# A graph layer and a mixture of experts on one core: x in 12 transfers, small inputs in one, last output half in blocks of 256, 128 and 128 columns

**Trace summary.** The page is one execution under the profiler, slowest core; times in us unless marked ns, Lnnn a source line. Parts: engine busy times, 40 slices in busy tenths (PEclk is TensorE's granted clock), DMA queues, the critical chain, the costliest instruction groups (busy, mean ns, idle before and its releaser), DMA issues.

```text
span 701.9 us, 7910 instructions
## 1 busy us (share of the span) xinstructions
PE 450.1 (64%) x3552; PEld 167.5 (24%) x3552; DVE 96.8 (14%) x239; ACT 53.0 (8%) x127; POOL 4.8 (1%) x10
## 2 busy tenths in 40 slices
PE   5999978991566665555456656555455556765475
PEld 3556645230112111121112111211112111211111
DVE  8905734100000000000000000000000000000000
ACT  3213411000000000000000000000000000000001
POOL 2000000000000000000000000000000000000000
PEclk9999995996777777778777777877777777787799
DMA  9999999999999999999999999999999999999996
GB/s 343 433 425 430 435 427 428 433 446 430 430 438 433 427 441 433 430 430 444 430 430 430 444 430 433 426 444 430 437 422 444 430 437 422 448 430 430 414 419 278
DMA packets 9546, 299.01 MB, mean 426 GB/s; under 512 B 1443, under 2 KB 1635, under 8 KB 2100
## 3 DMA queue, kind: packets, MB, share of 16 engines
q1 hardware_dynamic: 8976, 298.49, 98.9%
q10 hardware_dynamic: 518, 0.19, 0.1%
q0 software_dynamic: 32, 0.04, 0.0%
HBM read 298.32 MB, written 0.39 MB: 426 GB/s over the span
## 4 chain that ended last, share of the span: by engine, by line
DMA 63%; PE 32%; DVE 3%; issue 1%; SPq 1%; ACT 0%; DVEq 0%
DMA ring<-in_w 53%; PE bank L1058 20%; DMA ring<-in_gnn_w 6%; DMA ring<-in_w_end 4%; PE bank L830 3%; PE bank L1044 3%; PE bank L1020 2%; PE bank L833 2%; PE bank L957 1%; SPq L290 1%; PE bank L946 0%; PE bank L842 0%; DVE smx L636 0%; DVE ring L646 0%; DVE ring L638 0%
## 5 line engine op out<-in xcount | busy, mean ns | idle before, releaser
L1020 PE MATMUL bank<-ring,xT 128*32 128x512 f32 x1024 | 145.8, 733 | 101.7 <-DMA ring<-in_w 101.3
L1058 PE MATMUL bank<-ring,qk 128*32 128x512 f32 x960 | 137.7, 725 | 103.1 <-DMA ring<-in_w 102.3
L1020 PEld LDWEIGHTS bank<-ring,xT 128*32 128x32 f32 x1024 | 35.5, 132 | 210.4 <-DMA ring<-in_w 113.3
L1058 PEld LDWEIGHTS bank<-ring,qk 128*32 128x32 f32 x960 | 35.2, 130 | 193.1 <-issue 191.2
L830 PE MATMUL bank<-ring,qk 128*32 128x256 f32 (+1 forms) x384 | 42.5, 486 | 1.8 <-DMA ring<-in_gnn_w 1.0
L833 PE MATMUL bank<-ring,qk 128*32 128x256 f32 x192 | 42.5, 380 | 0.0
L787 DVE COPY qk<-bank 128x512 f32<-128x512 f32 x14 | 9.7, 691 | 233.9 <-PE bank L1032 233.9
L1044 PE MATMUL bank<-x_s,sc 128*96 128x512 f32 x62 | 34.1, 631 | 12.2 <-DVE x_s L798 11.4
L798 DVE COPY x_s<-bank 128x512 f32<-128x512 f32 x14 | 9.7, 691 | 225.1 <-PE bank L1058 225.1
L468 ACT ACTIVATE qk<-bank 128x512 f32<-128x512 f32 x16 | 9.6, 597 | 336.1 <-PE bank L1020 336.1
L830 PE MATMUL bank<-ring,xT 128*32 128x512 f32 (+1 forms) x288 | 33.3, 500 | 0.6 <-ACT xT L398 0.6
(11 more groups left out here) (190 smaller groups left out, 181.3 us busy)
## 6 DMA issues: line engine op xcount, KB each, us to landing
ring<-in_w SPq DMA_DIRECT2D x8, 4096.0 KB, 24.9
ring<-in_gnn_w SPq DMA_DIRECT2D x6, 2048.0 KB, 29.8
ring<-in_gnn_w SPq DMA_DIRECT2D x3, 4096.0 KB, 31.6
ring<-in_w SPq DMA_DIRECT2D x4, 2048.0 KB, 19.4
ring<-in_gnn_w SPq DMA_DIRECT2D x4, 1024.0 KB, 10.4
ring<-in_w SPq DMA_DIRECT2D x4, 1024.0 KB, 21.0
ring<-in_w_end SPq DMA_DIRECT2D x3, 1024.0 KB, 26.1
ring<-in_w_end SPq DMA_DIRECT2D x2, 512.0 KB, 26.1
```

The lines of the kernel that those rows point to most:

```text
L1020: last = mm(ps_h[SLOTS * j:SLOTS * (j + 1), :], xg[:, k, :], w[:, HALF * j:HALF * (j + 1)], start=(k == 0), stop=(k == W1C - 1))
L1058: last = mm(ps_y[d][SLOTS * j:SLOTS * (j + 1), :], h_T[:, P * c + SLOTS * j:P * c + SLOTS * (j + 1)], w[:, j, :], start=(c == 0), stop=(c ...
```

**Old kernel.**

| | before |
|---|---|
| median of three runs | 703.65 us (703.63 to 703.65) |
| profiled execution | 703.71 us |
| its span in the profile | 701.9 us |
| TensorE matmuls busy | 450.1 us, 64% |
| VectorE, ScalarE busy | 96.8 us, 53.0 us |
| mean DMA rate over the span | 426 GB/s |
| first of 40 slices of the span | 343 GB/s |
| last of 40 slices | 278 GB/s |
| DMA packets | 9546, of them 1443 under 512 B |
| queue of SyncE | 98.9% of the 16 engines' span |
| queue of ScalarE and its like (q10) | 518 packets, 0.19 MB, 0.1% |

**Computes.**

```python
x = x + gnn(layernorm(x), edges, edge_type, edge_type_weights, wq, bq, ..., wo, bo)
x = x + ffn(layernorm(x), gate_w, w1, w2)

def gnn(x, ...):
    q, k, v = x @ wq.T + bq, x @ wk.T + bk, x @ wv.T + bv
    q2, k2, v2 = (t @ w.T + b for t, w, b in ((q, wiq, biq), (k, wik, bik), (v, wiv, biv)))   # 16 heads of 64
    mask = build_mask(src, dst, softplus(edge_type_weights)[edge_type - 1])                   # 96 x 96, -inf without an edge
    attn = softmax(q2 @ k2.T / 8 + mask)
    return (attn @ v2) @ wo.T + bo

def ffn(x, gate_w, w1, w2):                    # 8 experts, top 2 of each token
    combine = softmax over the top 2 of x @ gate_w.T, else 0      # 96 x 8
    for e in range(8):
        h = relu(x @ w1[e].T)                  # 96 x 4096
        out += combine[:, e] * (h @ w2[e].T)   # w2[e]: 1024 x 4096
    return out
```

**Patch.** x is brought in by twelve transfers of eight rows, every fourth row of a block of 32: the eight of rows 0 to 63 are issued by SyncE ahead of the weights, the four of rows 64 to 95 by ScalarE ahead of its other inputs. The edge type weights (copied to every row on the host), the column biases and the gate weights become one array of 128 rows of 464 bytes, in one transfer. The last output half is cut into strips of 256, 128 and 128 columns; the pieces of w2 keep their sizes (three of 1 MB, of which two are the first strip's and one is the whole second strip, and two of 512 KB for the third strip), and a third PSUM bank and a second early store serve the added strip.

```diff
@@ -55,8 +55,8 @@
 LAYERS = 4
-STRIP = HALF // 2
-PIECES = ((0, 0, 2), (0, 2, 4), (1, 0, 2), (1, 2, 3), (1, 3, 4))
+STRIPS = ((0, 256), (256, 384), (384, 512))
+PIECES = ((0, 0, 2), (0, 2, 4), (1, 0, 4), (2, 0, 2), (2, 2, 4))
 LAST = E - 1
...
@@ -74,6 +74,7 @@
 THIRDS = 3
+X_SPLIT = 2 * T32
 WIDE = THIRDS * 256
...
@@ -93,12 +94,18 @@
 
+def strip_at(strip, c=0):
+
+    lo, hi = STRIPS[strip]
+    return 4 * (CT * lo + c * (hi - lo))
+
+
 def ring_slot(r):
...
 
-def gnn_moe_kernel(nc, x_d, rows_d, cols_d, etw_d, gnn_w_d, colb_d, bo_d, gate_d, w1_d, w2_d, w2_end_d, out_d):
+def gnn_moe_kernel(nc, x_d, rows_d, cols_d, small_d, gnn_w_d, bo_d, w1_d, w2_d, w2_end_d, out_d):
     with ExitStack() as ctx:
...
@@ -172,10 +179,11 @@
         mask = sb("mask", [N, N])
-        etw = sb("etw", [N, 4])
+        small = sb("small", [P, 4 + 6 * KT + KT * E + N])
+        etw = small[0:N, 0:4]
+        colb = small[:, 4:4 + 6 * KT].rearrange("p (i k) -> p i k", k=KT)
+        gate_w = small[:, 4 + 6 * KT:]
         sp = sb("sp", [N, 4, 4])
-        colb = sb("colb", [P, 6, KT])
-        gate_w = sb("gate_w", [P, KT * E + N])
         stat = sb("stat", [N, 2, 6])
...
@@ -282,7 +290,9 @@
         def _(sp_):
-            sp_.dma_start(x, x_d).then_inc(x_in, 16)
+            for a in range(0, X_SPLIT, T32):
+                for i in range(4):
+                    sp_.dma_start(x[a + i:a + T32:4, :], x_d[a + i:a + T32:4, :]).then_inc(x_in, 16)
             for g, n in GNN_MOVES:
...
@@ -310,8 +320,8 @@
                 for z, (strip, a, b) in enumerate(PIECES):
-                    sp_.wait_ge(chunk_used, used(W1C + CT + (CT * strip + b - 1) // 2 + 1 - RING))
-                    a, b = (STRIP * 4 * (CT * strip + c) for c in (a, b))
+                    a, b = strip_at(strip, a), strip_at(strip, b)
+                    sp_.wait_ge(chunk_used, used(W1C + CT + (b - 1) // CHUNK + 1 - RING))
                     sp_.dma_start(w[:, a:b], w2_end_d[:, a:b]).then_inc(strip_in[z], 16)
...
@@ -361,8 +371,11 @@
             sp_.wait_ge(strip_out, 1)
-            sp_.dma_start(out_d[:, HALF:HALF + STRIP], out_s[:, HALF:HALF + STRIP]).then_inc(stored, 16)
-            sp_.wait_ge(stored, 48)
+            sp_.dma_start(out_d[:, HALF:HALF + STRIPS[0][1]], out_s[:, HALF:HALF + STRIPS[0][1]]).then_inc(stored, 16)
+            sp_.wait_ge(strip_out, 2)
+            sp_.dma_start(out_d[:, HALF + STRIPS[1][0]:HALF + STRIPS[1][1]],
+                          out_s[:, HALF + STRIPS[1][0]:HALF + STRIPS[1][1]]).then_inc(stored, 16)
+            sp_.wait_ge(stored, 64)
 
...
@@ -379,10 +392,11 @@
         def _(act):
+            for a in range(X_SPLIT, N, T32):
+                for i in range(4):
+                    act.dma_start(x[a + i:a + T32:4, :], x_d[a + i:a + T32:4, :]).then_inc(x_in, 16)
             act.dma_start(rows_i, rows_d).then_inc(rows_in, 16)
-            act.dma_start(etw[:, :], etw_d.to_broadcast([N, 4])).then_inc(etw_in, 16)
-            act.dma_start(colb[:, :, :], colb_d).then_inc(colb_in, 16)
-            act.dma_start(gate_w[:, 0:KT * E], gate_d).then_inc(gate_in, 16)
+            act.dma_start(small[:, 0:4 + 6 * KT + KT * E], small_d).then_inc(small_in, 16)
             act.dma_start(bo_row, bo_d).then_inc(bo_in, 16)
...
@@ -479,14 +493,14 @@
             nc.scalar.copy(out_s[:, 0:HALF], ps_o[0][0:N, :]).then_inc(out_ready, 1)
-            act.wait_ge(strip_done, 1)
-            nc.scalar.copy(y_s[:, HALF:HALF + STRIP], ps_y[1][:, 0:STRIP]).then_inc(strip_y, 1)
-            act.wait_ge(strip_done, 2)
-            nc.scalar.copy(y_s[:, HALF + STRIP:D], ps_z[:, 0:STRIP]).then_inc(strip_y, 1)
-            act.wait_ge(strip_scat, 2)
-            nc.scalar.copy(out_s[:, HALF + STRIP:D], ps_o[1][0:N, STRIP:HALF]).then_inc(last_out, 1)
+            for strip, (lo, hi) in enumerate(STRIPS):
+                act.wait_ge(strip_done, strip + 1)
+                nc.scalar.copy(y_s[:, HALF + lo:HALF + hi], (ps_y[1], ps_z, ps_h)[strip][:, 0:hi - lo]).then_inc(strip_y, 1)
+            lo, hi = STRIPS[-1]
+            act.wait_ge(strip_scat, len(STRIPS))
+            nc.scalar.copy(out_s[:, HALF + lo:HALF + hi], ps_o[1][0:N, lo:hi]).then_inc(last_out, 1)
             act.wait_ge(last_out, 1)
-            act.dma_start(out_d[:, HALF + STRIP:D], out_s[:, HALF + STRIP:D]).then_inc(stored, 16)
+            act.dma_start(out_d[:, HALF + lo:HALF + hi], out_s[:, HALF + lo:HALF + hi]).then_inc(stored, 16)
 
...
@@ -537,13 +551,13 @@
                     iota_f[:, None, 0:E].to_broadcast([N, E, E]), ALU.is_gt))
-            dve.wait_ge(x_in, 16)
+            dve.wait_ge(x_in, 16 * N // 8)
             half_stats(x, 0)
...
 
-            dve.wait_ge(etw_in, 16)
+            dve.wait_ge(small_in, 16)
             step(ts(sp[:, 3, :], etw[:, :], -1.0, None, ALU.mult))
...
@@ -806,8 +820,9 @@
                     nc.vector.tensor_copy(y_s[:, HALF:D], ps_y[1][:, :]).then_inc(y_ready[1], 1)
-            dve.wait_ge(strip_scat, 1)
-            nc.vector.tensor_copy(out_s[:, HALF:HALF + STRIP], ps_o[1][0:N, 0:STRIP]).then_inc(strip_out, 1)
+            for strip, (lo, hi) in enumerate(STRIPS[:-1]):
+                dve.wait_ge(strip_scat, strip + 1)
+                nc.vector.tensor_copy(out_s[:, HALF + lo:HALF + hi], ps_o[1][0:N, lo:hi]).then_inc(strip_out, 1)
 
...
@@ -970,17 +985,19 @@
                     last.then_inc(chunk_used, 1)
-                w = slot(slots[W1C + CT], CT).rearrange("p (s c j d) -> p s c j d", s=2, c=CT, j=4)
+                w = slot(slots[W1C + CT], CT)
 
...
                     strip, a, b = PIECES[z]
-                    out = (ps_y[1], ps_z)[strip]
+                    lo, hi = STRIPS[strip]
+                    out = (ps_y[1], ps_z, ps_h)[strip]
                     pe.wait_ge(strip_in[z], 16)
...
                             f = P * c + SLOTS * j
-                            last = mm(out[SLOTS * j:SLOTS * (j + 1), 0:STRIP], h_T[:, f:f + SLOTS], w[:, strip, c, j, :],
+                            d = strip_at(strip, c) + j * (hi - lo)
+                            last = mm(out[SLOTS * j:SLOTS * (j + 1), 0:hi - lo], h_T[:, f:f + SLOTS], w[:, d:d + hi - lo],
                                       start=(c == 0), stop=(c == CT - 1))
...
@@ -988,8 +1005,10 @@
                     pe.wait_ge(strip_y, strip + 1)
-                    a = STRIP * strip
-                    mm(ps_o[1][0:N, a:a + STRIP], sc[:, :], y_s[:, HALF + a:HALF + a + STRIP], start=False, stop=False,
+                    if strip:
+                        pe.wait_ge(strip_out, strip)
+                    lo, hi = STRIPS[strip]
+                    mm(ps_o[1][0:N, lo:hi], sc[:, :], y_s[:, HALF + lo:HALF + hi], start=False, stop=False,
                        skip_group_check=True).then_inc(strip_scat, 1)
...
@@ -998,9 +1017,9 @@
                 strip_rows(3)
+                strip_scatter(1)
                 strip_rows(4)
-                pe.wait_ge(strip_out, 1)
-                strip_scatter(1)
+                strip_scatter(2)
 
...
@@ -1085,7 +1104,7 @@
 
-    return w.reshape(CT, P, 4, 2, STRIP).transpose(1, 3, 0, 2, 4).reshape(P, CT * CHUNK)
+    return np.concatenate([w[..., lo:hi].transpose(1, 0, 2, 3).reshape(P, -1) for lo, hi in STRIPS], axis=1)
 
...
@@ -1107,11 +1126,11 @@
         "cols": edges.reshape(3, EC, N).transpose(2, 0, 1),
-        "etw": g["edge_type_weights"].reshape(1, 4),
+        "small": np.concatenate([
+            np.broadcast_to(g["edge_type_weights"].reshape(1, 4), (P, 4)), colb.reshape(P, 6 * KT),
+            w["L0_ffn_gate_w"].T.reshape(KT, P, E).transpose(1, 0, 2).reshape(P, KT * E)], axis=1),
         "gnn_w": gnn,
-        "colb": colb,
         "bo": g["bo"].reshape(1, D),
-        "gate": w["L0_ffn_gate_w"].T.reshape(KT, P, E).transpose(1, 0, 2).reshape(P, KT * E),
         "w1": _layer_layout(w1.reshape(E, UNITS, W1C, P, CHUNK)),
```

More of the change, by code:

```diff
@@ L218, in gnn_moe_kernel @@
         assert 3 * N <= 384 and 5 * N <= HALF
-        x_in, rows_in, cols_in, etw_in, colb_in, gate_in, bo_in = (
-            sem(s) for s in ("x_in", "rows_in", "cols_in", "etw_in", "colb_in", "gate_in", "bo_in"))
+        x_in, rows_in, cols_in, small_in, bo_in = (
+            sem(s) for s in ("x_in", "rows_in", "cols_in", "small_in", "bo_in"))
         gnn_in = {g: sem(f"gnn_in{g}") for g, _ in GNN_MOVES}
@@ L403, in _ @@
             nc.scalar.activation(sp[:, 2, :], sp[:, 1, :], ACT.Ln, bias=1.0).then_inc(etw_ln, 1)
-            act.wait_ge(colb_in, 16)
+            act.wait_ge(small_in, 16)
             outs = (qvT, koT, q2T, k2T, qvT)
@@ L941, in _ @@
             pe.wait_ge(x3T_ready, 2)
-            pe.wait_ge(gate_in, 16)
+            pe.wait_ge(small_in, 16)
             pe.wait_ge(const_ready, 3)
```

**After the run.** The edit hardly moved the run time (+0.4%).

The changed kernel takes 706.36 us (median of seven runs, 705.89 to 707.39) against 703.65 us before: the ratio is 1.004 with a 95% interval of 1.0031 to 1.005, so it is slower by 2.7 us.

The account below looks back on a forecast made before the run. The prediction took the kernel as bound by its stream of weights, 299 MB at 433 GB/s. From 703.65 us it added 1.4 and took off 0.65 and 0.4, giving 704.0 us, range 702.3 to 705.6 us.

Parts of the forecast that it names:

- forecast's way: Start: a delay of the first weights counted at the start's near 290 GB/s, less the 0.3 MB left with x alone.
- the stream of weights sets the time: Whole kernel: DMA busy at 433 GB/s from 160 to 640 us; only the stream's start and what follows its last piece count.
- the price of dividing x: Start: eight x issues send the weights out about 3.0 us later; 0.6 MB missing costs 1.4 us at full rate.
- the length of an issue: SyncE's queue at the start: every issue holds its queue for about 0.4 us, even that of one 4 KB row.
- what a microsecond of delay costs: Start: the 3 us lost move near 290 GB/s of x and weights, about 0.9 MB; x alone leaves about 0.3 MB.
- The gain of the small array: Start, near 5 us: small inputs take 128 packets where they took 352, giving back 0.65 us.
- the forecast's own two microseconds: Start, near 5 us: two microseconds at 265 GB/s put down to small packets, each losing 0.4 us.
- the start of the changed kernel: First microseconds: later weights cost 1.4 us, fewer small packets give back 0.65 us, so 0.75 us net.
- The gain at the end: After the last piece: both copies fall by about 0.1 us each, the scatter matmul by about 0.2 us; gains 0.4 us.
- a later x adds nothing: Start: the later x does not add to the cost, as the first weights come later too.
- The way to a slower time that was named: Start: nothing of 0.65 us returns, issues take 0.5 us, weights 3.6 us later; 705.0 us. Slower by over 0.2%: chance 0.22.
- The low end of the range: Start: the whole slow ramp up to 7 us goes with the small packets; 702.3 us.

**Why the prediction was wrong, and where it was right.**

The kernel was forecast at 704.0 us, within 702.3 to 705.6 us, as no change to speak of; it took 706.36 us, 2.7 us more than before.

The main cause: the issues of x in strided rows hold SyncE's queue for 5.5 us, so the first weights are issued at 6.28 us where they were issued at 1.15 us, and the DMA engines, which set the time of the kernel from there to its end, run mostly empty until 7 us. By 10 us 1.37 MB less had moved than before, 3.2 us at the full rate of 433 GB/s, and none of it was made up. A kernel that differs from the one before by one wait, which holds the first weights until 6.39 us while x comes as early as ever, took 706.75 us against 703.82 us. A kernel with x in one transfer and the other two parts of the change took 702.33 us. The step between the rows is the larger part of it: with twelve transfers of eight adjacent rows the first weights went out at 3.52 us and the kernel took 703.73 us.

The parts, each from medians against the runs of before beside them, and each measured on top of the ones above it, so that they add up to the whole; the interval of a single kernel against before is some 0.7 us either way, and that of a difference of two wider:

| part | us | from |
|---|---|---|
| three strips in place of two | -0.7 | strips alone 703.22, before 703.92 |
| small inputs in one array, x whole | -0.8 | x whole 1.5 us under before, less the 0.7 of the strips |
| x in twelve transfers of adjacent rows | +1.3 | that kernel 0.2 us under before, x whole 1.5 us under |
| every fourth row in place of adjacent ones | +2.9 | changed kernel 2.7 us over before, adjacent rows 0.2 us under |
| sum | +2.7 | |

Three kernels differ from the one with x whole by the division of x alone, and show what a delay of the weights costs. x is 0.39 MB, 0.9 us of the stream; the last column is the forecast's own way of counting, the delay at the 290 GB/s of the slow start less the 0.3 MB of x:

| x in | weights issued later by | time longer by | delay less 0.9 us | forecast's way |
|---|---|---|---|---|
| six transfers, every second row | 2.1 us | 1.2 us | 1.2 us | 0.7 us |
| twelve, adjacent rows | 2.4 us | 1.3 us | 1.5 us | 0.9 us |
| twelve, every fourth row (the change) | 5.1 us | 4.2 us | 4.2 us | 2.7 us |

Point by point:

- That the stream of weights sets the time, and that only its start and what follows its last piece count, was right. The windows from 160 to 640 us show 433 GB/s in both kernels, and the first piece of the last half of w2 came 3.0 us later at the end of a run whose weights started 5.1 us later.
- The step that failed was the price of dividing x, forecast at 1.4 us and measured at 4.2 us, and it failed in both of its factors. The first is the length of an issue. It was taken as about 0.4 us for every transfer, from a transfer of one 4 KB row and one of the whole x (0.38 us each). The same trace had longer ones, 0.55 us for the edge rows and 0.84 us on GpSimd's queue, and none of every fourth row; the eight of the change took 0.62 us or more each, 0.69 us from one to the next, so the delay was 5.1 us and not 3.0 us.
- The second factor is what a microsecond of delay costs. The forecast let it lose only the 290 GB/s that the kernel before moves in its first microseconds, as if the stream, once late, would start at full rate. It did not: its slow first microseconds come later with it, so a delay is paid at the full 433 GB/s, less the bytes of x that fill it. With the measured 5.1 us the forecast's counting gives 2.7 us, and its sum 705.3 us; longer issues alone do not reach the 706.36 us. That for twelve transfers of adjacent rows the measured 1.3 us comes near the forecast's 1.4 us is luck: the delay was shorter than forecast, 2.4 us, and the price of it higher.
- The gain of the small array, forecast at 0.65 us, was 0.8 us with x whole; the forecast's own two microseconds at 0.4 us each would have given 0.8 us. With x whole and three strips, the rate from 6 to 7 us was 269 GB/s with three small transfers and 377 GB/s with one. In the changed kernel nothing of it is seen: there the small array has landed by 7.9 us, before the stream is up to its rate. The kernel whose weights wait until 6.39 us, with three small transfers, had moved 1.42 MB by 10 us and had the first piece of the last half at 692.98 us; the changed kernel, with one array, 1.40 MB and 692.97 us. That kernel's 5.2 us of delay cost 2.9 us (1.8 to 4.2 us by the interval), less than the 4.3 us that the delay less the 0.9 us of x would be, which fits: its small transfers no longer hamper the stream. So the start of the changed kernel cost 3.0 us in all, by its first piece of the last half, where 0.75 us was forecast. A kernel with x divided and three small transfers was not run, so that the small array brought nothing there rests on the two traces.
- The gain at the end was forecast as 0.4 us and was 0.7 us. In the run with the strips alone the time from the last piece's matmuls to the end of the span fell from 4.46 to 3.82 us: 0.2 us in the copies and their hand-over to the matmul, 0.2 us from the scatter matmul to the copy behind it, 0.1 us from there to the store, and 0.16 us in the store itself, which had been left out of the sum.
- That a later x adds nothing was right, and it was the strongest rival once the traces were seen: 4 us of added work ahead of the first layer norm, with x whole and the weights early, left the time at 702.18 us, against 702.33 us without it.
- The way to a slower time that was named, issues of 0.5 us and nothing back from the small array, gave 705.0 us. It had the right quantities and too small a step for the issue, and it too counted the delay at the rate of the slow start. The range left 1.6 us above the forecast, and the price of dividing x alone was missed by 2.8 us. The low end of the range, that the whole slow ramp up to 7 us goes with the small packets, is out: with one small array and x whole the stream still moved only 303 and 311 GB/s from 2 to 4 us, and only from 4 us on was it faster.

The Trainium skill, in DMA: Bandwidth & Descriptors, Issuing engines are not separate DMA queues, says of the time to initiate a DMA that it "is usually small relative to the DMA itself". For a single transfer of x the trace agrees: an issue of 0.62 us stands against 3.25 us from the start of the last issue to the landing of its data. For the eight in a row it does not hold: they carry 0.26 MB, 0.6 us of the stream's rate, and their issues took 5.5 us, as they came one after the other while the landings overlapped. The Trainium skill, in the same page's Rules for kernel authors, would have many small transfers joined into one, as under 64 KB most of the price is overhead. The runs agree: pieces of 32 KB cost 1.3 us over one transfer with adjacent rows, and with x whole the small inputs gained 0.8 us by being joined.

**What to carry to other kernels.**

Where one long stream of transfers sets the time, the time that issues take ahead of its first one on the same queue is paid at the full rate of the stream, less the bytes that those transfers bring; a slow start moves along with the stream and takes nothing off the price. Count issues there, and join small transfers into one. Price an issue from a row of the same shape: one transfer of whole rows says nothing of one with a step between rows. A gain can be hidden under a loss, or used up by it: without the division of x the rest of the change ran 1.5 us under before, with it 2.7 us over, and only runs with one part each showed it.

**What the runs showed of the hardware.**

- A transfer of eight adjacent rows of 4 KB took 0.30 us to issue (median), one of every fourth row 0.62 us, one of sixteen rows with a step of two 0.59 us, the whole x of 96 rows 0.38 us. Why the step doubles the issue is not shown by any run.
- 352 packets of 16 to 256 B that go beside the stream went with 265 to 306 GB/s from 5 to 7 us, where with 128 packets of 464 B it had 365 to 396 GB/s. Beside the stream the three small transfers took 6.9, 9.1 and 11.2 us from issue to landing and the one array 6.6 us; issued 1.1 us before the weights, in the changed kernel, the one array took 2.7 us.
- A stream whose first transfer is issued later has its slow first microseconds later too: the second and third microsecond behind the first weights moved 266 to 312 GB/s in the four profiles with the issue at 1.15 us, and 157 and 352 GB/s with the issue at 6.28 us.
- At the end, where TensorE waits for each piece, its granted clock fell to 0.50 in the profiled executions of the changed kernel and of the one with x whole, each 1.0 us above its median, and the same 16 instructions took 1.94 us in place of 1.07 us. In the changed kernel it was busy for 1.2 us from 689.0 to 692.2 us, when the clock fell. In the other six profiles these instructions took 1.07 us at a clock of 1.00; why it falls in some executions and not in others is not shown.
